# A new order for the layers of the last two tiles of a recommendation tower

## The chip, the cores and the metric

One Trainium2 chip; the kernel runs as one program on all 8 of its cores, each with its own 256 rows of the batch. No core talks to another. The metric is the device time of the slowest core in microseconds, median of several executions. Each core has TensorE (PE: matmuls, with weight loads beside them as PEld), VectorE (DVE), ScalarE (ACT), GpSimd (POOL) and SyncE (SP, which here only issues DMAs). Each engine works through its own queue in order; the engines wait for each other through semaphores.

## The reference

For each of 2048 rows, 39 embedding vectors of 16 numbers are looked up (x). Three layers of a compressed interaction network follow, then three dense layers. Cut to what matters:

```python
h = x                                              # (B, 39, 16)
for i in range(3):                                 # layer sizes 128, 128, 128
    out = relu(einsum('bfd,bgd,fgs->bsd', x, h, W[i]) + b[i])
    h, direct = (out[:, :64], out[:, 64:]) if i < 2 else (None, out)
    outs.append(direct)
z = sum(concatenate(outs, axis=1), axis=-1)        # (B, 256)
h = maximum(concatenate([z, dense_ctx], 1) @ W_top1 + b_top1, 0)   # 512
h = maximum(h @ W_top2 + b_top2, 0)                                # 256
y = h @ W_top3
```

## The kernel before, in words

**Tiles.** A core's 256 rows are cut into nine tiles: tiles 1 to 7 have 32 rows (512 columns, a row times its 16 components), tiles 0 and 8 have 16 rows (256 columns). `LAST` is 8. L1(7) stands for layer 1 of tile 7, and so on. Layers are counted from 0.

**A layer.** A layer is a contraction of products x times h with the weights into one accumulator bank of PSUM: acc0 for layer 0, acc1 for layer 1, acc2 for layer 2. Layer 0 has 7 chunks of up to 128 products, layers 1 and 2 have 20 each; the first ten chunks use the first half of h (H1_A or H2_A), the last ten the second half (H1_B or H2_B). `PLAN` groups the chunks into units. VectorE makes each unit's products (L572). Units are of three kinds. A "full" unit goes to TensorE in fp32 (L663; each chunk is two instructions in the trace). A split unit ("pool" or "own") is rounded to a shorter format by ScalarE (`round_z`, L762, tile z_hi); the rest z_lo = z - z_hi is made by GpSimd for "pool" units and by VectorE for "own" units (`make_lo`, L372). TensorE then takes two passes with z_hi (L652) and, some units later, one with z_lo (L640), the correction. Layer 1 has units 0 to 9, of which 4 (three chunks) and 8 (four chunks) are full; units 0 to 4 are its first ten chunks. Layer 2 has units 0 to 9 with 2, 5 and 8 full. Layer 0 has two split units and one full one.

**Between layers.** When a layer is accumulated, ScalarE adds the bias and applies relu (`finish`, L783 and L773, nine steps): eight steps copy four 32-row quarters each of the two halves of h into PSUM banks (H1 from layer 0, H2 from layer 1), where VectorE reads h; the ninth writes the half that goes to the output. `finish2` (L790) does layer 2. VectorE sums both over the 16 components (`sum_layers01`, `sum_layer2`, L584). Layer 0 of tile j reads h = x from a bank too, which ScalarE copies there (`copy_x`, L753). Three banks are shared in a ring for H1_A, H1_B, x, H2_A, H2_B (`h_place`).

**Order.** Every engine has the layers in the same order by hand: L0(0), then for each j: L1(j), L0(j+1), L2(j). For the last tile there is no L0(9): TensorE does L1(8), the first top layer for tiles 0 to 7 (`top_layer1(0)`, L686), then L2(8) with the second top layer (`top_layer2(0)`, L699) put in at three quarters of it, then the third top layer (L708) and all three for tile 8. ScalarE's nine `finish` steps of layer 1 stand partly in front of layer 2's roundings and partly between them (`FINISHES_AT_ONCE`, `LATE_FINISH`).

**Loads.** SyncE issues the loads of x for each tile: `load_base`, `load_pairs` (layer 0) once the layer 0 products of the tile before are made, `load_wide` (layers 1 and 2).

Of the kernel before, what the change touches and what calls it, by code (L numbers as in the profile page):

```python
# [165 lines left out]
assert len(split_units(1)) > max(COPY_X_AT, FINISH2_AT) and len(split_units(2)) == len(LATE_FINISH)  # L166
POOL_UNITS = count("pool", ORDER)


# [4 lines left out]

def unit_no(j, layer, u):

    kind = kind_of(plan_at(j, layer), u)
    if layer == 0:
        if j == 0:
            return count(kind, ORDER_FIRST[:u])  # L180
        j -= 1
    n = count(kind, ORDER_FIRST) + j * count(kind, ORDER) + count(kind, ORDER[:ORDER.index((layer, u))])
    if j == LAST and layer == 2:
        n -= count(kind, ORDER0)
    return n


def contractions(layer):

    order, owed = [], []  # L190
    for u, _, _ in units(layer):
# [4 lines left out]
    return order + [("lo", o) for o in owed]  # L196


def h_place(j, which):

    return (5 * j + which) % H_RING

# [29 lines left out]
def build(nc, t):  # L232
    with ExitStack() as ctx:
# [55 lines left out]
        h_bank = bank[3:6]  # L289
        spare, late = h_bank[h_place(LAST, X_AGAIN)], h_bank[h_place(LAST, H2_A)]  # L290
        top1_bank = (acc0[:, 0:ROWS], acc0[:, ROWS:2 * ROWS], spare[:, 0:ROWS], spare[:, ROWS:2 * ROWS])
        top2_bank = (acc1[:, 0:ROWS], acc1[:, ROWS:2 * ROWS])
        y_bank = late[0:1, 0:ROWS]
# [44 lines left out]
        def wide_of(j, t0, t1):  # L338

            return chunks_of(x_wide[:, j % WIDE_RING, :], j, t0, t1)  # L340

        def z_of(kind, n):
            return z_own[:, :, :] if kind == "own" else z_pool[:, n % Z_RING[kind], :, :]
# [12 lines left out]
        def wait_accumulated(eng, j, layer):  # L356

            p = plan_at(j, layer)
            _, u = contractions(p)[-1]
            eng.wait_ge(used[kind_of(p, u)], unit_no(j, layer, u) + 1)  # L360
# [43 lines left out]
        def _(pool):  # L404
# [18 lines left out]

            for j in range(TILES):
                los = [(l, u) for l, u in ORDER if kind_of(l, u) == "pool" and not (l == 0 and j == LAST)]
                if j + AHEAD < TILES:
                    pool.wait_ge(x_stored[j % AHEAD], 16 * in_slot(j, STORES))
                for i, (layer, u) in enumerate(los):
                    if not lo_on_vector(j + (layer == 0), layer, u):
                        make_lo(pool, j + (layer == 0), layer, u)  # L430
                    if j + AHEAD < TILES:
                        gather(j + AHEAD, gathers_at(j + AHEAD, i))

# [78 lines left out]
        def _(dve):  # L512
# [25 lines left out]

            def products(j, layer, owed=None):

                r = slice(0, P if layer else PAIR_ROWS)
                p = plan_at(j, layer)
                for u, c0, c1 in units(p):
                    if layer == 0 and c0 == first_pairs(j):
                        dve.wait_ge(pairs_loaded, 16 * PAIR_GROUPS * (j + 1))
# [54 lines left out]

            for j in range(TILES):
# [5 lines left out]
                if j < LAST:  # L607
                    dve.wait_ge(first_pairs_loaded, 16 * PAIR_GROUPS * (j + 2))
                    dve.wait_ge(x_again_made, j + 2)
                    owed = products(j + 1, 0, owed)  # L610
                if j:
                    sum_layer2(j - 1)
                    sum_layers01(j - 1)
                if owed:
                    make_lo(dve, *owed)
                owed = products(j, 2)
                if owed:
                    make_lo(dve, *owed)
            sum_layers01(LAST)
            sum_layer2(LAST)  # L620

        @block.tensor
        def _(pe):
            def contract(j, layer, acc, between=None):

                cols = slice(0, COLS[j])
                p = plan_at(j, layer)

                def operands(c):
# [37 lines left out]

                steps = {"full": whole, "hi": with_hi, "lo": with_lo}
                order = contractions(p)
                for i, (part, u) in enumerate(order):  # L670
                    if between and i == len(order) * 3 // 4:
                        between()
                    steps[part](*units(p)[u], final=((part, u) == order[-1]))

# [28 lines left out]
            def top_layer3(part):  # L703
# [6 lines left out]
                ins.then_inc(y_made, 1)  # L710

            pe.wait_ge(w0_added, 1)
# [6 lines left out]
            contract(0, 0, acc0)  # L719
            for j in range(TILES):  # L720
# [4 lines left out]
                contract(j, 1, acc1)  # L725
                if j == 0:
                    wait_weights(pe, [0])
                if j < LAST:
                    pe.wait_ge(out0, FINISHES * (j + 1))
                    contract(j + 1, 0, acc0)  # L730
                else:
                    pe.wait_ge(top_weights, 16 * 7)
                    top_layer1(0)
# [13 lines left out]
        def _(act):  # L747
# [17 lines left out]
            def finish(j, layer, step):  # L765

                acc, bias, done = (acc0, b0, out0) if layer == 0 else (acc1, b1, out1)
                cols = slice(0, COLS[j])
# [7 lines left out]
                if step == 0:  # L776
                    wait_accumulated(act, j, layer)
                if layer == 0 and step == QUARTERS and j:
                    wait_a_used(act, j - 1, 2)
                part, q = divmod(step, QUARTERS)  # L780
                h = h_bank[h_place(j, ((H1_A, H1_B), (H2_A, H2_B))[layer][part])]
# [4 lines left out]
            def finish2(j):  # L786
                wait_accumulated(act, j, 2)
                if j:
                    act.wait_ge(sums[1], j)
                nc.scalar.activation(direct2[:, 0:COLS[j]], acc2[:, 0:COLS[j]], ACT.Relu, bias=b2[:, :]).then_inc(out2, 1)  # L790

# [55 lines left out]
            w2_owed = [u for u, _, _ in units(2) if u not in W2_FIRST_UNITS]  # L847
            for j in range(TILES):
                for i, u in enumerate(split_units(1)):
                    if i == COPY_X_AT and j < LAST:  # L850
# [10 lines left out]
                if j < LAST:  # L861
                    for u in split_units(0):
                        round_z(j + 1, 0, u)
                if j == 0:
# [75 lines left out]
```

## Time and profile before

| | us |
|---|---|
| median of 3 runs | 370.95 (370.28 to 374.43) |
| the profiled execution | 369.83 |
| its span on the slowest core (core 1) | 368.3 |
| spans of the 8 cores | 362.1 to 368.3 |
| busy on core 1: TensorE, VectorE, GpSimd, ScalarE | 320.2, 283.9, 259.6, 243.8 |

The span runs from the first to the last instruction of a core; the execution's time also holds what lies around it, 1.5 us. The busy times are averages over the whole span: the first 40 us have little to do for TensorE, from 95 to 314 us six tiles pass at 36.5 us each, and the last 54 us are the end of tile 7, the half tile and the top layers.

### The profile page before, as it was taken

What the parts mean: (1) busy time and instruction counts of PE and PEld (TensorE: products, weight loads), DVE (VectorE), ACT (ScalarE), POOL (GpSimd) and SP (SyncE); (2) the same over time, 40 slices, a digit from 0 to 9 for tenths busy, and PEclk for the clock granted to TensorE, in tenths of its full rate; (3) what the DMA queues carried; (4) which work ended last, traced back from release to release, by engine and by line L of the source; (5) the groups of instructions that cost most, each with busy time, mean ns of one, the idle gap of its engine ahead of it and who ended that gap; (6) DMA issues with size and microseconds to landing.
All of it is one profiled execution on the core that took longest, in us unless ns stands there. A gap on an engine that the chain in (4) does not pass through costs nothing.

```text
span 368.3 us, 4948 instructions; the slowest of 8 cores (362.1 to 368.3 us)
## 1 busy us (share of the span) xinstructions
PE 320.2 (87%) x1201; PEld 214.8 (58%) x1201; DVE 283.9 (77%) x299; ACT 243.8 (66%) x368; POOL 259.6 (70%) x181
## 2 busy tenths in 40 slices
PE   0055099989999999999999999999999999799997
PEld 0043086756556655665566566656665666459686
DVE  1321199799799989998999899999989995985610
ACT  0520466974997499749975997599659965972911
POOL 4777038989799979997999798776856583754320
PEclk9995559999999999999999999999999999899997
DMA  7746289699679669945695839283922420000000
GB/s 200 198 92 124 80 195 223 111 186 190 103 189 210 117 142 198 216 83 135 140 193 82 181 75 205 47 189 74 214 40 78 85 58 2 0 1 3 0 0 2
DMA packets 22945, 42.89 MB, mean 116 GB/s; under 512 B 15445, under 2 KB 17710, under 8 KB 20818
## 3 DMA queue, kind: packets, MB, share of 16 engines
q1 hardware_dynamic: 17590, 38.29, 48.6%
q10 hardware_dynamic: 2767, 3.62, 3.4%
q0 software_dynamic: 2560, 0.66, 2.8%
q8 instruction: 11, 0.18, 0.2%
q14 instruction: 17, 0.14, 0.2%
HBM read 41.89 MB, written 0.97 MB: 116 GB/s over the span
## 4 chain that ended last, share of the span: by engine, by line
PE 68%; ACT 16%; issue 6%; another core or an unknown queue 3%; DMA 3%; DVE 2%; ACTq 1%; POOL 0%; DVEq 0%; POOLq 0%
PE bank L663 28%; PE bank L652 25%; PE bank L640 12%; ACT bank L783 9%; ACT z_hi_pool L762 5%; DMA embedding_rows<-in_tables,table_row 2%; DVE z_pool L572 2%; PE bank L699 2%; ACT w_hi L797 1%; PE bank L686 1%; DMA ids_and_starts<-in_ids_and_starts 1%; ACTq L396 1%; ACT direct L773 1%; ACT z_hi_own L762 1%
## 5 line engine op out<-in xcount | busy, mean ns | idle before, releaser
L372 POOL TENSOR_TENSOR z_lo_pool<-z_pool,z_hi_pool 128x1024 fp32r<-128x1024 f32 (+4 forms) x96 | 182.1, 1903 | 60.0 <-ACT z_hi_pool L762 51.2
L663 PE MATMUL bank<-z_full,w_full 128*128 128x512 f32 (+6 forms) x318 | 133.2, 555 | 0.0
L762 ACT ACTIVATE z_hi_pool<-z_pool 128x1024 fp32r<-128x1024 f32 (+4 forms) x98 | 82.6, 860 | 54.2 <-DVE z_pool L572 47.8
L783 ACT ACTIVATE bank<-bank,b 32x512 f32<-32x512 f32 (+1 forms) x144 | 85.9, 597 | 37.5 <-remote 18.8
L572 DVE TENSOR_TENSOR z_pool<-x_wide,bank 128x1024 f32<-128x1024 f32 (+2 forms) x90 | 83.7, 954 | 19.7 <-ACT bank L783 19.6
L409 POOL DMA_INDIRECT embedding_rows<-in_tables,table_row x80 | 76.9, 961 | 30.1 <-DVE z_lo_pool L372 14.3
L663 PEld LDWEIGHTS bank<-z_full,w_full 128*128 128x128 f32 (+3 forms) x318 | 60.6, 193 | 45.2 <-issue 40.3
L652 PE MATMUL bank<-z_hi_pool,w_hi 128*128 128x512 f32 (+5 forms) x169 | 72.1, 431 | 8.2 <-ACT z_hi_pool L762 7.6
L572 DVE TENSOR_TENSOR z_full<-x_wide,bank 128x1536 f32<-128x1536 f32 (+5 forms) x45 | 70.7, 1571 | 0.7 <-PE bank L663 0.7
L652 PE MATMUL bank<-z_hi_pool,w_lo 128*128 128x512 f32 (+5 forms) x169 | 62.7, 375 | 0.0
L640 PE MATMUL bank<-z_lo_pool,w_hi 128*128 128x512 f32 (+5 forms) x169 | 60.8, 428 | 0.3 <-POOL z_lo_pool L372 0.3
L372 DVE TENSOR_TENSOR z_lo_own<-z_own,z_hi_own 128x1024 fp32r<-128x1024 f32 (+4 forms) x53 | 50.4, 950 | 10.3 <-ACT z_hi_own L762 8.1
L572 DVE TENSOR_TENSOR z_own<-x_wide,bank 128x1024 f32<-128x1024 f32 (+2 forms) x45 | 41.3, 918 | 11.1 <-ACT bank L783 9.3
L652 PEld LDWEIGHTS bank<-z_hi_pool,w_hi 128*128 128x128 f32 (+2 forms) x169 | 32.5, 193 | 26.2 <-issue 21.8
L762 ACT ACTIVATE z_hi_own<-z_own 128x1024 fp32r<-128x1024 f32 (+4 forms) x53 | 42.6, 803 | 1.4 <-issue 0.2
L652 PE MATMUL bank<-z_hi_own,w_hi 128*128 128x512 f32 (+3 forms) x88 | 34.1, 390 | 10.5 <-ACT z_hi_own L762 10.4
L640 PEld LDWEIGHTS bank<-z_lo_pool,w_hi 128*128 128x128 f32 (+2 forms) x169 | 31.3, 190 | 15.1 <-issue 10.8
L652 PEld LDWEIGHTS bank<-z_hi_pool,w_lo 128*128 128x128 f32 (+2 forms) x169 | 32.8, 194 | 7.9 <-issue 3.9
L652 PE MATMUL bank<-z_hi_own,w_lo 128*128 128x512 f32 (+3 forms) x88 | 32.6, 373 | 0.0
L652 PEld LDWEIGHTS bank<-z_hi_own,w_hi 128*128 128x128 f32 (+1 forms) x88 | 16.9, 192 | 18.1 <-issue 15.9
L640 PE MATMUL bank<-z_lo_own,w_hi 128*128 128x512 f32 (+3 forms) x88 | 26.9, 370 | 0.0
L572 DVE TENSOR_TENSOR z_full<-x_pairs,bank 117x1536 f32<-117x1536 f32 (+2 forms) x11 | 15.5, 1413 | 11.7 <-issue 5.5
(38 smaller groups left out, 156.2 us busy)
## 6 DMA issues: line engine op xcount, KB each, us to landing
x_wide<-x_rows SPq DMA_DIRECT2D x28, 640.0 KB
x_pairs<-x_rows SPq DMA_DIRECT2D x21, 390.0 KB
x_pairs<-x_rows SPq DMA_DIRECT2D x21, 156.0 KB
top<-in_W ACTq DMA_DIRECT2D x2, 1280.0 KB
x_base<-x_rows SPq DMA_DIRECT2D x21, 78.0 KB
embedding_rows<-in_tables,table_row POOLq DMA_INDIRECT x80
x_wide<-x_rows SPq DMA_DIRECT2D x4, 320.0 KB
x_pairs<-x_rows SPq DMA_DIRECT2D x6, 195.0 KB
```

The lines of the kernel that those rows point to most:

```text
L372: eng.tensor_tensor(lo[r], z_of(kind, n)[r, m, cols], hi[r].bitcast(F32), ALU.subtract).then_inc(lo_made[kind], 1)
L396: return eng.dma_start(dram(j, row, [[DIM, n], [GATHER_FIELDS[j] * COLS[j], gathers], [1, DIM]]), src)
L409: pool.indirect_dma_start(out=rows[:, j % AHEAD, g * DIM:(g + 1) * DIM], out_offset=None, in_=t["tables"], in_offset=bass.IndirectOffsetOn ...
L572: nc.vector.tensor_tensor(out, fields, by, ALU.mult).then_inc(made[kind], 1)
L640: ins = nc.tensor.matmul(acc[:, cols], w_of[r, w, :], z[r, c - c0, :], start=False, stop=(final and c == c1 - 1))
L652: nc.tensor.matmul(acc[:, cols], part[layer][r, w, :], z_hi[kind][r, n % HI_RING[kind], c - c0, cols], start=(c == 0 and part is w_hi), st ...
L663: ins = nc.tensor.matmul(acc[:, cols], w_of, z_full[r, n % FULL_RING, c - c0, cols], start=(c == 0), stop=(final and c == c1 - 1))
L686: ins = nc.tensor.matmul(top1_bank[m][:, cols], w[:, m * P:(m + 1) * P], x, start=(i == 0), stop=(i == len(passes) - 1))
L699: ins = nc.tensor.matmul(top2_bank[m][:, cols], wt2[:, k, m * P:(m + 1) * P], act1[:, k, cols], start=(k == 0), stop=(k == steps - 1))
L762: nc.scalar.activation(z_hi[kind][r, n % HI_RING[kind], m, 0:COLS[j]], z_of(kind, n)[r, m, 0:COLS[j]], ACT.Copy).then_inc(hi_made[kind], 1)
L773: nc.scalar.activation(direct01[half, j % 2, cols], acc[HALF:P, cols], ACT.Relu, bias=bias[HALF:P, :]).then_inc(done, 1)
L783: nc.scalar.activation(h[q * QUARTER:(q + 1) * QUARTER, cols], acc[src, cols], ACT.Relu, bias=bias[src, :]).then_inc(done, 1)
```

## The change

The last two tiles (7, called `PREV`, and 8) leave the pattern. Instead of L1(7), L0(8), L2(7), L1(8), first top layer, L2(8) the order is: the first ten chunks of L1(7) (`HALF_A`, units 0 to 4), L0(8), the rest of L1(7) (`HALF_B`), L1(8), L2(7), L2(8). All engines follow it: VectorE's products, GpSimd's corrections (`SEGMENTS`), TensorE's contractions and ScalarE's roundings. The first top layer stands inside L2(8), ahead of the tenth of its 17 steps, and the second ahead of the sixteenth. Tile 8 accumulates layer 1 in acc0 and layer 2 in acc1 (`acc_of`), and the h banks of the two tiles are placed by a table (`H_TAIL`). ScalarE's `finish` steps are spread by tables: those of L0(8) behind the third rounding of the rest of L1(7) and into L1(8) (`TAIL_H1`, `TAIL_L1`), those of L1(7) inside L1(8) and L2(7) (`TAIL_L1`, `TAIL_L2`), those of L1(8) inside L2(7) and L2(8) (`TAIL_L2`, `TAIL_END`). `copy_x(8)` stands ahead of the third rounding of L1(7). The core of the diff:

```diff
+TOP1_AT, TOP2_AT = 9, 15
+TAIL_COPY_X_AT = 2
+TAIL_H1 = ((), (), (0, 1, 2, 3, 4), (5, 6))
+TAIL_L1 = ((("h1", 7), ("h1", 8)), (), (), (("h2", 0),), (("h2", 1),), (("h2", 2),), (("h2", 3),), (("h2", 4),))
+TAIL_L2 = ((("prev", 5),), (("prev", 6),), (("prev", 7),), (("prev", 8),),
+           (("last", 0), ("last", 1)), (("last", 2), ("last", 3)), (("last", 4),))
+TAIL_END = ((5,), (6,), (7, 8), (), (), (), ())
+TAIL_FINISH2_AT, TAIL_TOP1_AT = 4, 5
...
+PREV = LAST - 1
+HALF_A = [u for u, _, c1 in units(1) if c1 <= X_SLOTS]
+HALF_B = [u for u, c0, _ in units(1) if c0 >= X_SLOTS]
...
+H_TAIL = {(PREV, H1_A): RING7[0], (PREV, H1_B): RING7[1], (PREV, X_AGAIN): RING7[2], (LAST, H1_A): RING7[0],
+          (LAST, H1_B): RING7[2], (PREV, H2_A): RING7[1], (PREV, H2_B): RING7[0], (LAST, H2_A): RING7[2],
+          (LAST, H2_B): RING7[1]}
...
+            return (acc0, acc0, acc1)[layer] if j == LAST else (acc0, acc1, acc2)[layer]
... VectorE
+            owed = products(PREV, 1, None, HALF_A)
+            dve.wait_ge(first_pairs_loaded, 16 * PAIR_GROUPS * TILES)
+            dve.wait_ge(x_again_made, TILES)
+            owed = products(LAST, 0, owed)
+            owed = products(PREV, 1, owed, HALF_B)
+            sum_layer2(PREV - 1)
+            sum_layers01(PREV - 1)
+            owed = products(LAST, 1, owed)
+            owed = products(PREV, 2, owed)
+            sum_layers01(PREV)
+            owed = products(LAST, 2, owed, ALL[2][:-2])
+            sum_layer2(PREV)
+            owed = products(LAST, 2, owed, ALL[2][-2:])
... TensorE
+            pe.wait_ge(out1, FINISHES * PREV)
+            contract(PREV, 1, HALF_A)
+            pe.wait_ge(out0, FINISHES * LAST)
+            contract(LAST, 0)
+            contract(PREV, 1, HALF_B)
+            pe.wait_ge(out0, FINISHES * TILES)
+            contract(LAST, 1)
+            pe.wait_ge(out2, PREV)
+            contract(PREV, 2)
+            pe.wait_ge(out1, FINISHES * LAST)
+            pe.wait_ge(top_weights, 16 * 7)
+            contract(LAST, 2, between=((TOP1_AT, top_first_layer1), (TOP2_AT, top_first_layer2)))
... ScalarE
+            for i, u in enumerate(u for u in HALF_A if kind_of(1, u) != "full"):
+                if i == DIRECT0_AT:
+                    finish(PREV, 0, 2 * QUARTERS)
+                if i == TAIL_COPY_X_AT:
+                    copy_x(LAST)
+                round_z(PREV, 1, u)
+            for u in split_units(0):
+                round_z(LAST, 0, u)
+            for i, u in enumerate(u for u in HALF_B if kind_of(1, u) != "full"):
+                round_z(PREV, 1, u)
+                if i == 0:
+                    finish2(PREV - 1)
+                for step in TAIL_H1[i]:
+                    finish(LAST, 0, step)
+            for i, u in enumerate(split_units(1)):
+                round_z(LAST, 1, u)
+                for what, step in TAIL_L1[i]:
+                    finish(*((LAST, 0) if what == "h1" else (PREV, 1)), step)
+            for i, u in enumerate(split_units(2)):
+                round_z(PREV, 2, u)
+                for what, step in TAIL_L2[i]:
+                    finish(LAST if what == "last" else PREV, 1, step)
+            for i, u in enumerate(split_units(2)):
+                round_z(LAST, 2, u)
+                for step in TAIL_END[i]:
+                    finish(LAST, 1, step)
+                if i == TAIL_FINISH2_AT:
+                    finish2(PREV)
+                if i == TAIL_TOP1_AT:
+                    top1_relu(0)
             top2_relu(0)
             finish2(LAST)
```

## Rows read from the trace of the kernel before

**Rows 1.** View of cores: span and mean granted clock of two cores

```profile
core 1: 368.3 us, clock 0.953
...
core 3: 367.4 us, clock 0.992
```

**Rows 2.** Timeline of TensorE, core 1: start, us, operation, [idle before and releaser]

```profile
279.74 0.47 PE L652 MATMUL bank<-z_hi_pool,w_hi 128*128 128x512 f32 x1 [0.48 <-ACT z_hi_pool L762]
...
314.47 0.47 PE L652 MATMUL bank<-z_hi_pool,w_hi 128*128 128x512 f32 x1 [1.79 <-ACT z_hi_pool L762]
...
316.22 0.51 PE L652 MATMUL bank<-z_hi_pool,w_hi 128*128 128x512 f32 x1 [1.05 <-ACT z_hi_pool L762]
```

**Rows 3.** Windows of core 1: stretch, length, busy time per engine, granted clock, DMA

```profile
294.60:309.80 15.20, 15.20 (x55) 9.77 (x54) 14.28 (x15) 7.55 (x11) 10.81 (x6) 1.00 0.17 36
278.60:294.50 15.90, 15.42 (x53) 9.53 (x52) 15.18 (x15) 14.81 (x20) 10.28 (x5) 1.00 0.26 58
...
332.60:340.40 7.80, 7.80 (x55) 7.30 (x53) 5.26 (x9) 2.64 (x5) 3.42 (x4) 1.00 0.01 3
340.40:347.30 6.90, 6.47 (x25) 3.85 (x24) 4.09 (x8) 6.17 (x14) 3.22 (x3) 1.00 0.00 0
347.30:358.50 11.20, 11.17 (x69) 10.44 (x70) 3.52 (x6) 3.78 (x9) 2.55 (x3) 1.00 0.00 0
...
316.20:319.90 3.70, 3.68 (x7) 2.29 (x8) 3.69 (x5) 3.58 (x6) 3.62 (x2) 0.54 0.00 0
```

**Rows 4.** Chain that ended last, core 1: start, us, what

```profile
309.01 0.94 PE bank L640 x4
...
321.92 2.58 PE bank L663 x6
```

**Rows 5.** The same chain, core 3

```profile
308.89 0.94 PE bank L640 x4
320.31 2.58 PE bank L663 x6
```

**Rows 6.** The same chain, core 7

```profile
301.70 0.94 PE bank L640 x4
315.49 2.58 PE bank L663 x6
```

**Rows 7.** Timeline of ScalarE, core 1

```profile
293.82 2.01 ACT L762 ACTIVATE z_hi_pool<-z_pool 128x1024 fp32r<-128x1024 f32 x2
...
301.16 0.39 ACT L753 ACTIVATE bank<-x_base 117x256 f32<-117x256 f32 x1
...
310.04 3.32 ACT L783 ACTIVATE bank<-bank,b 32x512 f32<-32x512 f32 x5 [3.02 <-PE bank L640]
```

**Rows 8.** Timeline of VectorE, core 1

```profile
307.80 1.27 DVE L584 TENSOR_REDUCE tower<-direct 128x32 f32<-128x512 f32 x2
312.86 1.82 DVE L572 TENSOR_TENSOR z_pool<-x_wide,bank 128x512 f32<-128x512 f32 x2 [3.79 <-ACT bank L783]
```

**Rows 9.** ScalarE's groups by form, 241 us to the end: count, busy, mean ns, idle

```profile
L783 ACT ACTIVATE bank<-bank,b 32x512 f32<-32x512 f32 x35 | 22.6, 644 | 5.4 <-PE bank L640 4.6
L762 ACT ACTIVATE z_hi_pool<-z_pool 128x1024 fp32r<-128x1024 f32 x18 | 18.9, 1058 | 7.6 <-DVE z_pool L572 7.4
L762 ACT ACTIVATE z_hi_pool<-z_pool 128x512 fp32r<-128x512 f32 x14 | 8.7, 628 | 8.3 <-DVE z_pool L572 8.2
...
L783 ACT ACTIVATE bank<-bank,b 32x256 f32<-32x256 f32 x16 | 6.9, 431 | 3.7 <-PE bank L640 3.3
...
L762 ACT ACTIVATE z_hi_pool<-z_pool 128x256 fp32r<-128x256 f32 x3 | 1.2, 412 | 1.7 <-PE bank L640 1.5 <-DVE z_pool L572 0.3
```

**Rows 10.** Timeline of SyncE's queue, core 1: DMA issues

```profile
273.91 2.87 SPq L457 DMA_DIRECT2D x_pairs<-x_rows  x6
```

**Rows 11.** Timelines of ScalarE and TensorE at the end, core 1

```profile
355.74 0.81 ACT L814 ACTIVATE top<-bank,bt 128x240 f32<-128x240 f32 x2 [3.71 <-PE bank L699]
...
358.49 0.97 PE L708 MATMUL bank<-top,wt 128*1 128x240 f32 x4
```

More of the change, by code:

```diff
@@ L167, with number_units, contractions @@
 POOL_UNITS = count("pool", ORDER)
+assert len(split_units(0)) == 2
+PREV = LAST - 1
+HALF_A = [u for u, _, c1 in units(1) if c1 <= X_SLOTS]
+HALF_B = [u for u, c0, _ in units(1) if c0 >= X_SLOTS]
+ALL = [[u for u, _, _ in units(l)] for l in range(3)]
+SEGMENTS = ([(0, 0, ALL[0])] +
+            [seg for j in range(PREV) for seg in ((j, 1, ALL[1]), (j + 1, 0, ALL[0]), (j, 2, ALL[2]))] +
+            [(PREV, 1, HALF_A), (LAST, 0, ALL[0]), (PREV, 1, HALF_B), (LAST, 1, ALL[1]), (PREV, 2, ALL[2]),
+             (LAST, 2, ALL[2])])
 def gathers_at(j, i):
     return range(i * GATHERS[j] // POOL_UNITS, (i + 1) * GATHERS[j] // POOL_UNITS)
-def unit_no(j, layer, u):
[L177 to L188, printed above, removed]
+def number_units():
+    numbers, counted = {}, {}
+    for j, layer, us in SEGMENTS:
+        for u in us if plan_at(j, layer) != FIRST else [u for u, _, _ in units(FIRST)]:
+            kind = kind_of(plan_at(j, layer), u)
+            numbers[j, layer, u] = counted.get(kind, 0)
+            counted[kind] = numbers[j, layer, u] + 1
+    return numbers
+NUMBERS = number_units()
+def unit_no(j, layer, u):
+    return NUMBERS[j, layer, u]
+def contractions(layer, us):
     order, owed = [], []
-    for u, _, _ in units(layer):
+    for u in us:
         split = kind_of(layer, u) != "full"
@@ L196, in contractions @@
     return order + [("lo", o) for o in owed]
+RING7 = [(5 * PREV + k) % H_RING for k in range(H_RING)]
+H_TAIL = {(PREV, H1_A): RING7[0], (PREV, H1_B): RING7[1], (PREV, X_AGAIN): RING7[2], (LAST, H1_A): RING7[0],
+          (LAST, H1_B): RING7[2], (PREV, H2_A): RING7[1], (PREV, H2_B): RING7[0], (LAST, H2_A): RING7[2],
+          (LAST, H2_B): RING7[1]}
+FREE_AT_END = RING7[0]
 def h_place(j, which):
-    return (5 * j + which) % H_RING
+    return H_TAIL[j, which] if j >= PREV else (5 * j + which) % H_RING
 def lo_on_vector(j, layer, u):
@@ L340, in wide_of, with acc_of @@
             return chunks_of(x_wide[:, j % WIDE_RING, :], j, t0, t1)
+        def acc_of(j, layer):
+            return (acc0, acc0, acc1)[layer] if j == LAST else (acc0, acc1, acc2)[layer]
         def z_of(kind, n):
@@ L358, in wait_accumulated @@
             p = plan_at(j, layer)
-            _, u = contractions(p)[-1]
+            _, u = contractions(p, HALF_B if (j, layer) == (PREV, 1) else [u for u, _, _ in units(p)])[-1]
             eng.wait_ge(used[kind_of(p, u)], unit_no(j, layer, u) + 1)
@@ L422, in _ @@
                 pool.wait_ge(lo_made["pool"], EARLY_LO)
[L424 to L427, printed above, removed]
+            for j in range(TILES - AHEAD):
+                los = [(l, u) for l, u in ORDER if kind_of(l, u) == "pool"]
+                pool.wait_ge(x_stored[j % AHEAD], 16 * in_slot(j, STORES))
                 for i, (layer, u) in enumerate(los):
@@ L430, in _ @@
                         make_lo(pool, j + (layer == 0), layer, u)
-                    if j + AHEAD < TILES:
-                        gather(j + AHEAD, gathers_at(j + AHEAD, i))
+                    gather(j + AHEAD, gathers_at(j + AHEAD, i))
+            for j, layer, us in SEGMENTS[1 + 3 * (TILES - AHEAD):]:
+                for u in us:
+                    if kind_of(layer, u) == "pool":
+                        make_lo(pool, j, layer, u)
         @block.sync
@@ L537, in _, with products @@
             weights_lo(2, end=len(W2_FIRST_UNITS))
-            def products(j, layer, owed=None):
+            def products(j, layer, owed=None, us=None):
                 r = slice(0, P if layer else PAIR_ROWS)
@@ L543, in products @@
                 for u, c0, c1 in units(p):
+                    if us is not None and u not in us:
+                        continue
                     if layer == 0 and c0 == first_pairs(j):
@@ L599, in _ @@
             products(0, 0)
-            for j in range(TILES):
+            for j in range(PREV):
                 if j == 0:
@@ L606, in _ @@
                     weights_lo(2, first=len(W2_FIRST_UNITS))
[L607 to L610, printed above, removed]
+                dve.wait_ge(first_pairs_loaded, 16 * PAIR_GROUPS * (j + 2))
+                dve.wait_ge(x_again_made, j + 2)
+                owed = products(j + 1, 0, owed)
                 if j:
@@ L623, in _, with contract @@
         def _(pe):
-            def contract(j, layer, acc, between=None):
-                cols = slice(0, COLS[j])
+            def contract(j, layer, us=None, between=None):
+                cols, acc = slice(0, COLS[j]), acc_of(j, layer)
                 p = plan_at(j, layer)
+                all_units = [u for u, _, _ in units(p)]
+                us = us or all_units
                 def operands(c):
@@ L668, in contract @@
                 steps = {"full": whole, "hi": with_hi, "lo": with_lo}
-                order = contractions(p)
+                order = contractions(p, us)
                 for i, (part, u) in enumerate(order):
-                    if between and i == len(order) * 3 // 4:
-                        between()
-                    steps[part](*units(p)[u], final=((part, u) == order[-1]))
+                    for at, insert in between or ():
+                        if i == at:
+                            insert()
+                    steps[part](*units(p)[u], final=((part, u) == order[-1] and us[-1] == all_units[-1]))
             def top_layer1(part):
@@ L718, in _ @@
                                  start=True, stop=True)
-            contract(0, 0, acc0)
-            for j in range(TILES):
+            contract(0, 0)
+            for j in range(PREV):
                 if j:
@@ L777, in finish @@
                     wait_accumulated(act, j, layer)
-                if layer == 0 and step == QUARTERS and j:
+                if layer == 0 and step == QUARTERS and 0 < j < LAST:
                     wait_a_used(act, j - 1, 2)
+                if (j, layer, step) == (PREV, 1, QUARTERS):
+                    wait_a_used(act, LAST, 1)
+                if (j, layer, step) == (LAST, 1, QUARTERS):
+                    wait_a_used(act, PREV, 2)
                 part, q = divmod(step, QUARTERS)
@@ L847, in _ @@
             w2_owed = [u for u, _, _ in units(2) if u not in W2_FIRST_UNITS]
-            for j in range(TILES):
+            for j in range(PREV):
                 for i, u in enumerate(split_units(1)):
-                    if i == COPY_X_AT and j < LAST:
+                    if i == COPY_X_AT:
                         copy_x(j + 1)
```

41 lines of the change are left out of this document (19 added, 22 removed).

## The prediction

> **What bounds the kernel now.** I read the view of cores first: the slowest core is core 1 with 368.3 us, and core 3 of the same die is within 0.9 us of it [rows 1]. So what core 1 gains counts only down to the next core. Then the timeline of TensorE, for the places where it waits: it starts L2(7) at 314.47 after 1.79 us of idleness, so it had ended L0(8) at 312.68, and it stops again for 1.05 us before the second unit, both times for a rounded product (z_hi) of ScalarE [rows 2]. A tile in the steady part has only the second of these stops, and 0.48 us of it [rows 2]. The windows show the rest: TensorE is busy throughout L1(7), and throughout L2(6) but for that 0.48 us; L1(8) takes 7.8 us, the first top layer 6.9 us of which 0.43 is idle, L2(8) with the second top layer 11.2 us [rows 3]. So TensorE bounds, and what can be won by a new order is its idleness and whatever follows from that.
>
> Something follows: from 316.2 to 319.9 the granted clock is 0.54 of full speed, so mostly the lower level, 1.2 GHz [rows 3]. The chains price it. On core 1, 12.91 us lie between the start of the last four passes of L1(7) (309.01) and the first long full unit of L2(7) (321.92) [rows 4]; on core 3 11.42 us (308.89 to 320.31) [rows 5], with the same two stops. The clock costs 1.5 us. On the other six cores the same stretch takes from 12.9 us to the 13.8 of core 7 [rows 6], so core 3 is the exception.
>
> Why the stop? L0(8) has half as many columns, so it hides only half as much of the chain from the last pass of L1(7) to the first rounded product of L2(7). ScalarE waits for TensorE until 310.04 and makes five copies in 3.32 us [rows 7]; VectorE, idle for 3.79 us, starts L2(7) at 312.86 [rows 8].
>
> **The change, part by part.** The arithmetic is the same: no instruction is added or removed, and no DMA moves; SyncE's queue is unchanged.
>
> *L2(7) behind L1(8).* TensorE now has 7.8 us of other work (L1(8)) between L1(7) and L2(7), where it had 2.9 us (L0(8)) [rows 2, 3]. This removes the stop at L2(7) if the chain fits. I work it from T1, the end of L1(7). The chain on ScalarE up to the second rounding of L2(7), which is the tight one: six copies of h2(7) at 0.64, the roundings of L1(8)'s units 5, 6, 7, 9 at 0.63, 0.41, 0.63, 0.41, then L2(7)'s units 0 and 1 at 0.63 and 1.06 [rows 9]. Sum: 3.84 + 2.08 + 1.69 = 7.6 us, and twelve gaps of 0.03 us (five copies of 0.64 take 3.32, [rows 7, 9]) make 8.0. VectorE's share adds about 0.3, since unit 9 must wait for a correction that waits for a rounding: 8.3. TensorE wants that rounding at T1 + 7.8 + 0.46 (the first unit's two passes) = 8.26. So the stop shrinks from 2.84 to a few tenths; I take 0.2, against the 0.48 of a steady tile. Bounds: 0 if ScalarE's pieces fall between VectorE's, 0.8 if each of the four roundings waits 0.2 us for its product.
>
> *L1(8) behind the rest of L1(7).* Its h1 comes from L0(8), which now ends earlier, with half of L1(7) (7.5 us) to hide nine copies of 0.43 us [rows 9]. ScalarE can begin them as soon as L0(8) ends, near 305, and needs four to let VectorE begin (1.8 us). VectorE is the later one: the same L1(7) products, L0(8) products and two sums, in another order, end as before at 309.07 [rows 8]. TensorE reaches L1(8) at 294.6 + 15.2 + 2.9 = 312.7 [rows 2, 3]. VectorE and ScalarE are 3.6 us ahead: nothing lost. The cover would be gone if h1 came 5 us later; then L1(8) would start with a stop like that of L2(7) before.
>
> *L0(8) in the middle of L1(7).* Its products now begin near 297 instead of 305. Their loads were issued at 273.9 [rows 10], 23 us ahead; nothing. But the copy of x (0.39 us [rows 7]) now stands behind two roundings of L1(7)'s first half, where ScalarE paces TensorE: the roundings of units 1 and 2 end at 295.83 [rows 7], and TensorE, which starts at 294.6 and has three chunks of 0.46 us ahead (two passes each; L1(7)'s 15.2 us are 39 such passes of 0.23 and seven full chunks of 0.88) before unit 2, wants the second at 296.0. The next unit is as tight. So about 0.4 us is lost here (0.2 if the first piece's slack holds, 0.4 if none). finish2(6) leaves its place too, but only TensorE's L2(7) waits for it, 9 us later.
>
> *L2(8) behind L2(7), the top layers inside it.* h2(8) is copied during L2(7), 15 us before L2(8): the 0.43 us of idleness in front of L2(8) [rows 3] goes. The first top layer moves from in front of L2(8) to behind unit 6 of it. It needs the layer-2 sums of tile 7: finish2(7) follows the end of L2(7), some 0.7 us on ScalarE (a copy of 512 columns [rows 9]) behind a rounding, then a sum of 0.65 us (two take 1.27 [rows 8]): ready by about 2.8 us after L2(7), and TensorE arrives after 4.0 us (by L1(8)'s 7.8 us, which are 39 passes of 0.12 for its split chunks and seven full chunks of 0.44, the 19 passes and four full chunks ahead of it). Nothing.
>
> *The end.* Before, the second top layer's relu (0.81 us from 355.74) lay under a full unit, and the third top layer began 358.49 [rows 11]. Now only the last two corrections (0.5 us) stand between, so the third layer begins about 0.15 us late; finish2(8), behind the relu, still makes its sum by the time the third layer is through. Cost 0.2; bounds 0 and 0.5.
>
> **Sum.** TensorE's own work from 294.6: L1(7) 15.2, L0(8) 2.9, L2(7) 15.9 (a steady layer with its 0.48 stop), L1(8) 7.8, first top layer 6.5, L2(8) with the second 11.2: 59.5 us [rows 2, 3]. Before it took 358.5 - 294.6 = 63.9. Difference 4.4: 2.4 of idleness beyond a steady tile, 1.5 of clock, 0.4 in front of L2(8), rounded. New: 0.4 (x copy) + 0.2 - 0.48 (stop of L2(7)) + 0.2 (end) = 0.3. Gain 4.1 us on core 1: 364.2. Core 3 has no clock to regain: 367.4 - 2.6 = 364.8, now the slowest [rows 1]. The profiled execution's time was 369.83, 1.5 above its span, so 366.3; the median shown, 370.95, is 1.1 above that execution. Which core is slowest varies, so I place the forecast between 366.3 and 367.4: 366.8.
>
> **A rule against it.** The row of 316.2 to 319.9 says that two stops of 1.79 and 1.05 us came just ahead of the lower level [rows 2, 3]. The Trainium skill (TensorE: Matmul & The Clock Gate, "Why this matters for your kernels") lets only longer gaps than these two lower the clock. By that rule the 1.5 us isn't owed to the stop and needn't come back; the trace, with seven cores of eight against one, speaks for the stop. The same page ("Loop structure matters more than you think") wants all contraction steps of one output back to back, which the split of L1(7) breaks.
>
> **The rivals.**
> *The clock doesn't come back* (0.16). The lower level falls elsewhere in the tail, or the slowest core is one that never had it. For: core 3. Gain 2.6: 368.3.
> *A new wait takes the place of the old* (0.15). ScalarE's queue is in order, and copies of h2(7) that wait for TensorE stand in front of L1(8)'s roundings. If VectorE weren't 3.6 us ahead at T1, each of the four roundings would wait for a product, and TensorE with it; at 0.7 to 1 us each that is 3 to 4 us, and a lowered clock can follow. Against: VectorE's end at 309.07 [rows 8]. About no change: 370.5.
> *Slower: the narrow layers run at the lower clock* (0.08). If the broken contraction leaves TensorE at 1.2 GHz in L0(8), L1(8) and L2(8), their passes take twice as long: 2.9 + 7.8 + 7.9 = 18.6 us more at most. From 4.1 us of such work on the gain is gone, from 7.8 us on the kernel is over 1% slower. With L0(8) and L1(8) alone: 370.95 - 4.1 + 10.7 = 377.6. Against: L1(8) already runs at a granted clock of 1.00 with the same narrow passes [rows 3]; nothing in its operands changes.
>
> **How the numbers follow.** The forecast (gain 3 to 5 us, 365.9 to 368) has 0.61. About 1% (3.7 us) is what a measurement here can tell from no change. Of the forecast 0.55 lies beyond that, 0.06 within; the two rivals without a clear gain add 0.31 to "within": 0.37. Slower 0.08. The range runs from 365.0 (all stops gone, nothing at the end, and the fastest run shown as base) to 370.0, which takes in the clock rival and the better part of the new wait.
>
> **What would show it.** Right: TensorE idle under 0.5 us at the start of L2(7) and none in front of L2(8); the granted clock 1.00 from L0(8) to the end of L2(8); the third top layer some 4 us earlier on core 1; VectorE starting L1(8) 3 us or more before TensorE. Wrong: a stop of 1 us or more at L1(8) or L2(7), ended by a rounding; a stretch at the lower clock behind the split of L1(7); or a first top layer that waits for its sums.

## The result and the profile after

| | before | after |
|---|---|---|
| median of 21 runs each | 372.38 us | 368.52 us |
| ratio, 95% interval | | 0.9921 (0.9895 to 0.9947) |
| span of the slowest core in the profiled execution | 368.3 (core 1) | 366.6 (core 2) |
| start of L1(7) to start of the third top layer, the 8 cores | 62.4, 63.8 to 63.9 (six cores), 64.8 | 61.0 to 61.1 (all) |

The kernel is faster by 0.8%, 2.9 us, where 4.1 us at 1.1% was forecast. The ratio leaves out disturbed executions, which the medians don't. The last line is the better measure of the change: it covers just the reordered stretch, and hardly differs between cores. What comes before it (gathers, first tiles) and behind it differs between the cores by more than the change is worth: in the kernel before L1(7) starts between 287.3 and 294.6 us by core, and in both kernels 7.1 to 9.6 us lie between the third top layer for tiles 0 to 7 and that for tile 8.

The view of cores after, for two cores (answers to [rows 1]):

```profile
core 2: 366.6 us, clock 0.951
core 3: 365.3 us, clock 0.960
```

The timeline of TensorE after, core 2 (answers to [rows 2] and, in the last line, [rows 11]):

```profile
295.72 0.47 PE L708 MATMUL bank<-z_hi_pool,w_hi 128*128 128x512 f32 x1 [0.24 <-ACT z_hi_pool L835]
...
320.26 0.40 PE L708 MATMUL bank<-z_hi_pool,w_hi 128*128 128x512 f32 x1
320.51 0.40 PE L708 MATMUL bank<-z_hi_pool,w_lo 128*128 128x512 f32 x1
321.88 0.47 PE L708 MATMUL bank<-z_hi_pool,w_hi 128*128 128x512 f32 x1 [0.97 <-ACT z_hi_pool L835]
...
354.95 0.97 PE L765 MATMUL bank<-top,wt 128*1 128x240 f32 x4 [0.23 <-ACT top L891]
```

The first line is the unit behind the copy of x: a stop of 0.24 us. L2(7) starts at 320.26 without the 1.79 us of before, but stops for 0.97 us at its second unit. The third top layer waits 0.23 us. These three are all the stops that the view of core 2 marks between the start of L1(7) and the third top layer: 1.44 us instead of 3.3.

The windows of core 2 after (answers to [rows 3]): L1(7)'s first half, the rest of L1(7), L1(8), L2(7), L2(8) with both top layers, and what follows.

```profile
293.90:301.90 8.00, 7.76 (x28) 4.83 (x27) 7.38 (x9) 3.88 (x6) 6.03 (x3) 1.00 0.25 51
...
304.70:312.30 7.60, 7.60 (x29) 4.93 (x28) 7.50 (x11) 6.86 (x15) 4.36 (x4) 1.00 0.01 2
312.30:320.30 8.00, 7.92 (x55) 7.38 (x54) 6.59 (x11) 6.22 (x12) 4.60 (x6) 1.00 0.00 0
320.30:336.80 16.50, 15.53 (x55) 9.59 (x54) 13.83 (x17) 12.35 (x20) 11.75 (x7) 1.00 0.00 1
336.80:355.00 18.20, 17.85 (x94) 14.46 (x93) 6.07 (x10) 6.39 (x14) 4.67 (x4) 1.00 0.00 1
355.00:366.60 11.60, 9.14 (x48) 8.01 (x48) 0.42 (x1) 2.21 (x9) 0.00 (x0) 0.63 0.01 2
```

The granted clock is 1.00 up to 355, where the kernel before fell to 0.54 in L2(7) [rows 3]. It falls only behind the third top layer, and so it does on all eight cores.

Where the difference lies, stage by stage (core 1 before, core 2 after, in us):

| stage | before | forecast | after |
|---|---|---|---|
| L1(7) and L0(8) | 18.1 | 18.5 | 18.4 |
| L1(8) | 7.8 | 7.8 | 8.0 |
| L2(7), from the end of what stands ahead of it | 19.9 | 15.6 | 16.5 |
| L2(8), first and second top layer, up to the third | 18.1 | 17.9 | 18.2 |
| sum | 63.9 | 59.8 | 61.0 |

Of the 1.2 us missing against the forecast 0.9 lie in L2(7).

### The profile page after: what moved, and what is told of

The parts are those of the page before. It is cut to its first block, busy times and chain, and to the rows that moved or that the text cites. A ratio compares the mean times of both kernels' runs of the same rounds, so it can differ in the third digit from the quotient of the medians.

```text
span 366.6 us, 4950 instructions; the slowest of 8 cores (359.0 to 366.6 us)
## 1 busy us (share of the span) xinstructions
PE 322.0 (88%) x1201; PEld 217.3 (59%) x1201; DVE 283.7 (77%) x299; ACT 243.7 (66%) x368; POOL 260.1 (71%) x181
## 4 chain that ended last, share of the span: by engine, by line
PE 57%; ACT 18%; issue 11%; DVE 6%; DMA 3%; another core or an unknown queue 2%; POOL 1%; ACTq 1%; SPq 1%; DVEq 0%; POOLq 0%
PE bank L719 22%; PE bank L708 20%; PE bank L696 10%; ACT bank L860 9%; ACT z_hi_pool L835 6%; DVE z_pool L612 3%; PE bank L743 3%; DMA embedding_rows<-in_tables,table_row 2%; PE bank L756 2%; ACT z_hi_own L835 2%; ACT direct L846 1%; POOL embedding_rows L445 1%; DVE z_full L612 1%; DVE z_lo_own L408 1%
## 5 line engine op out<-in xcount | busy, mean ns | idle before, releaser
L408 POOL TENSOR_TENSOR z_lo_pool<-z_pool,z_hi_pool 128x1024 fp32r<-128x1024 f32 (+3 forms) x96 | 182.1, 1905 | 59.2 <-ACT z_hi_pool L835 51.9
L835 ACT ACTIVATE z_hi_pool<-z_pool 128x1024 fp32r<-128x1024 f32 (+3 forms) x98 | 82.9, 859 | 53.7 <-DVE z_pool L612 51.4
L696 PE MATMUL bank<-z_lo_pool,w_hi 128*128 128x512 f32 (+5 forms) x169 | 60.5, 427 | 0.4 <-POOL z_lo_pool L408 0.3
L784 PE MATMUL bank<-z_pool 117*128 117x256 f32 x10 | 4.5, 633 | 19.3 <-DMA x_rows<-embedding_rows 19.3
```

The costliest lines, as they stand in the source:

```text
L408: eng.tensor_tensor(lo[r], z_of(kind, n)[r, m, cols], hi[r].bitcast(F32), ALU.subtract).then_inc(lo_made[kind], 1)
L696: ins = nc.tensor.matmul(acc[:, cols], w_of[r, w, :], z[r, c - c0, :], start=False, stop=(final and c == c1 - 1))
L835: nc.scalar.activation(z_hi[kind][r, n % HI_RING[kind], m, 0:COLS[j]], z_of(kind, n)[r, m, 0:COLS[j]], ACT.Copy).then_inc(hi_made[kind], 1)
```

## The experiments

The stretch from L1(7)'s start to the third top layer ("the stretch") is the measure in all of them; the ratios are to the kernel before on the same chip.

**1. Does the old stop cost the clock?** The kernel before, with matmuls in the idle time that nothing reads:

```diff
+                if j == LAST - 1:
+                    for _ in range(4):
+                        nc.tensor.matmul(acc2[:, 0:2 * P], w_full[2][:, 0, :], w_full[2][:, 0:2, :], start=True, stop=True)
                 contract(j, 2, acc2, ...
```

> The kernel before, with four fp32 matmuls of 256 columns (1.8 us of work that nothing reads) put into the idle time in front of L2(7), into the accumulator that L2(7) overwrites. Nothing else moves; the wait of L2(7) stays as long as it was. Theory: the lower clock behind that place comes from the idle time. Then the granted clock stays at 1.00 on all cores, the chain from the last passes of L1(7) to the first long full unit of L2(7) takes 11.4 us on every core instead of 12.9, and the ratio to the kernel before is about 0.996. Rival: the clock falls for another reason (gaps as short as these don't lower it): 12.9 us, ratio 1.000.

Measured: the stretch takes 62.4 us on all eight cores, ratio 0.9954 (0.9919 to 0.9988). Core 1's timeline, its chain, and a window:

```profile
312.24 1.89 PE L742 MATMUL bank<-w_full 128*128 128x256 f32 x8
...
315.95 0.47 PE L652 MATMUL bank<-z_hi_pool,w_hi 128*128 128x512 f32 x1 [1.05 <-ACT z_hi_pool L765]
```

```profile
308.74 0.94 PE bank L640 x4
320.16 2.58 PE bank L663 x6
```

```profile
314.00:322.00 8.00, 6.88 (x23) 4.04 (x23) 7.89 (x9) 7.73 (x13) 6.73 (x4) 1.00 0.00 0
```

The useless work only takes the place of the idleness: L2(7) starts no earlier, and the second stop of 1.05 us is still there. But the clock stays at 1.00 on all cores, and the chain takes 11.42 us instead of 12.91 [rows 4]. So the idle time took the clock on seven cores of eight, and on these 1.5 of the change's 2.9 us is this. Core 3, which had kept the clock, gains only 1.3 us in the stretch (62.36 to 61.04). The Trainium skill (TensorE: Matmul & The Clock Gate, "Why this matters for your kernels") lets only longer gaps than these lower the clock; here it fell behind stops of 1.79 and 1.05 us, and the measurement decides.

**2. Does the place of the copies matter?** The changed kernel with the first five copies of h2(7) together behind L1(8)'s last rounding:

```diff
-TAIL_L1 = (..., (("h2", 0),), (("h2", 1),), (("h2", 2),), (("h2", 3),), (("h2", 4),))
+TAIL_L1 = (..., (), (), (), (), (("h2", 0), ("h2", 1), ("h2", 2), ("h2", 3), ("h2", 4)))
```

> The changed kernel with the first five copies of h2(7) taken out of their places between L1(8)'s roundings and put together behind its last one. Theory 1 (ScalarE's queue sets the stop): the copies begin near 317 instead of 312.5 and the first products of L2(7) wait for four of them, so TensorE stops about 1.1 us at the first unit of L2(7) and 1.3 us at the second: 2.4 us in all, 62.4 us from L1(7) to the third top layer. If such a stop also takes the clock, another 1.5 us on the cores where it falls: 63.9 us, and the gain over the kernel before is gone. Rival (the spreading of the copies doesn't matter, L1(8) alone hides them): no change, 61.0 us.

Measured: 62.8 us on one core, 64.0 to 65.1 on the others; ratio 1.0016 (0.9974 to 1.0059). Core 2's timeline and a window:

```profile
320.23 0.47 PE L708 MATMUL bank<-z_hi_pool,w_hi 128*128 128x512 f32 x1 [1.83 <-ACT z_hi_pool L835]
321.98 0.77 PE L708 MATMUL bank<-z_hi_pool,w_hi 128*128 128x512 f32 x1 [1.05 <-ACT z_hi_pool L835]
```

```profile
319.40:327.00 7.60, 5.72 (x15) 3.77 (x16) 7.49 (x8) 7.13 (x10) 6.05 (x3) 0.78 0.00 1
```

The old stops are back almost to the digit (1.79 and 1.05 before), 2.9 us in all where theory 1 had 2.4, and the clock falls behind them on all cores but the one at 62.8 us. With the copies in one block the new order of layers gains nothing over the kernel before: the order alone is not enough. The new places of the copies without the new order were not run.

**3. Is half of L1(7) needed as cover for h1(8)?** The split moved behind unit 8:

```diff
-HALF_A = [u for u, _, c1 in units(1) if c1 <= X_SLOTS]
-HALF_B = [u for u, c0, _ in units(1) if c0 >= X_SLOTS]
+HALF_A = [u for u, _, c1 in units(1) if c1 < WIDE_CHUNKS]
+HALF_B = [u for u, _, c1 in units(1) if c1 == WIDE_CHUNKS]
-TAIL_H1 = ((), (), (0, 1, 2, 3, 4), (5, 6))
+TAIL_H1 = ((0, 1, 2, 3, 4, 5, 6),)
```

> The changed kernel with L1(7) split behind its unit 8 instead of unit 4: only unit 9 stands between L0(8) and L1(8). Theory: the half of L1(7) is the cover for the copies of h1(8). Without it TensorE has 0.7 us of work behind L0(8), while nine copies of 0.43 to 0.47 us stand in ScalarE's queue and L1(8) waits for all nine: a stop of about 4 us at L1(8), 65.3 us from L1(7) to the third top layer, 66.8 where the clock falls too. Rival: VectorE and ScalarE are far enough ahead to hide them anyway: 61 us.

Measured: 66.7 to 67.0 us on every core, ratio 1.0111 (1.0043 to 1.018). Core 0:

```profile
315.85 0.55 PE L708 MATMUL bank<-z_hi_own,w_hi 128*128 128x256 f32 x1 [4.17 <-ACT direct L846]
```

```profile
315.90:324.00 8.10, 8.10 (x40) 7.59 (x41) 6.34 (x11) 6.34 (x12) 4.77 (x5) 0.67 0.00 0
```

The stop of 4.17 us ends with the ninth copy ("direct"), as the theory had it, and the lower clock follows on all cores. So the half of L1(7) is the cover.

**4. Must the first top layer stand inside L2(8)?**

```diff
-TOP1_AT, TOP2_AT = 9, 15
+TOP1_AT, TOP2_AT = 0, 15
```

> The changed kernel with the first top layer in front of L2(8), where the kernel before had it, instead of inside. Theory: there it waits for tile 7's layer-2 sums, ready 4.0 us after L2(7) ends (finish2 behind a rounding of L2(8), then the sum); TensorE does 0.6 us of it and stops for 3.4: 64.4 us from L1(7) to the third top layer, 65.9 where the clock falls. Rival: the place of the top layer doesn't matter: 61 us.

Measured: 68.4 to 70.0 us, ratio 1.0159 (1.0097 to 1.0221). Core 1, timeline and windows:

```profile
340.02 0.64 PE L743 MATMUL bank<-top 16*128 16x240 f32 x2 [1.47 <-ACT direct L846]
340.58 0.67 PE L743 MATMUL bank<-tower,top 128*128 128x240 f32 x2
342.52 0.99 PE L743 MATMUL bank<-tower,top 128*128 128x240 f32 x2 [1.27 <-DVE tower L624]
...
351.95 0.75 PE L708 MATMUL bank<-z_hi_pool,w_hi 128*128 128x256 f32 x1
```

```profile
338.50:342.50 4.00, 1.29 (x5) 0.60 (x5) 3.33 (x5) 3.51 (x7) 2.02 (x2) 1.00 0.01 4
342.50:350.00 7.50, 7.48 (x16) 4.19 (x16) 0.00 (x0) 0.81 (x2) 0.00 (x0) 0.51 0.00 0
350.00:354.00 4.00, 4.00 (x14) 3.14 (x13) 0.00 (x0) 0.81 (x2) 0.00 (x0) 0.50 0.00 0
354.00:358.00 4.00, 4.00 (x20) 3.75 (x19) 2.74 (x4) 0.63 (x1) 1.28 (x1) 0.71 0.00 0
358.00:365.50 7.50, 7.28 (x44) 6.68 (x43) 0.00 (x0) 0.59 (x2) 1.28 (x1) 1.00 0.00 0
```

The stops came where they were expected, 1.47 us for the last copy of h2(8) and 1.27 for the sum, 2.74 in all and not 3.4. The price of the clock was far off. Behind the second stop TensorE worked through the rest of the top layer without a pause, and still the clock stayed at 0.5 until about 356, some 4 us after L2(8) had started (351.95). Against the changed kernel this core lost 8.9 us, 6.2 more than the two stops; by core the clock cost 4.7 to 6.2 us, where 1.5 was expected.

**5. What is the new stop of 0.97 us?** Two copies of h2(7) taken out from in front of L2(7)'s second rounding:

```diff
-TAIL_L1 = (..., (("h2", 3),), (("h2", 4),))
-TAIL_L2 = ((("prev", 5),), (("prev", 6),), (("prev", 7),), (("prev", 8),),
+TAIL_L1 = (..., (("h2", 3),), ())
+TAIL_L2 = ((), (("prev", 4), ("prev", 5)), (("prev", 6), ("prev", 7)), (("prev", 8),),
```

> The changed kernel with two of ScalarE's copies of h2(7) (quarters 5 and 6, steps 4 and 5) moved from in front of the second rounding of L2(7) to behind it; steps 6, 7 and 8 stay in the same order behind. Theory 1: the stop of 0.97 us at the second unit of L2(7) is ScalarE's queue, two copies of 0.65 us ahead of the rounding. Then the stop falls to about 0.2 us (VectorE makes that product by 319.8, the rounding takes 1.06, TensorE wants it near 320.7), and the stretch from the start of L1(7) to the third top layer falls from 61.0 to 60.3 us. Theory 2 (rival): VectorE's product is what is late; then the stop stays at 0.9 to 1.0 us. The time against the kernel before: 0.990 by theory 1, 0.992 by theory 2; the trace decides.

Measured: 61.6 to 61.7 us on all cores, 0.6 more than the changed kernel; ratio 0.993 (0.9896 to 0.9964). Core 2:

```profile
321.79 0.47 PE L708 MATMUL bank<-z_hi_pool,w_hi 128*128 128x512 f32 x1 [0.26 <-ACT z_hi_pool L835]
...
324.21 0.47 PE L708 MATMUL bank<-z_hi_pool,w_hi 128*128 128x512 f32 x1 [0.40 <-ACT z_hi_pool L835]
...
326.17 0.47 PE L708 MATMUL bank<-z_hi_own,w_hi 128*128 128x512 f32 x1 [0.57 <-ACT z_hi_own L835]
```

ScalarE's roundings of L2(7)'s first two units in the same run, core 2:

```profile
319.45 0.63 ACT L835 ACTIVATE z_hi_pool<-z_pool 128x512 fp32r<-128x512 f32 x1 [0.18 <-DVE z_pool L612]
320.58 1.06 ACT L835 ACTIVATE z_hi_pool<-z_pool 128x1024 fp32r<-128x1024 f32 x1 [0.50 <-DVE z_pool L612]
```

The stop itself fell to 0.26, as theory 1 had it, so the two copies were what it waited for. But units 3 and 4 now wait, and the stretch is 0.6 us longer, not 0.7 shorter. In both kernels all copies up to step 7 stand ahead of unit 4's rounding. Moved behind unit 1's, two of them leave ScalarE idle in front of it, where it waits for VectorE: 0.18 and 0.50 us, which the changed kernel filled with copies. Neither theory had that.

**6. Three edits against the three stops.** The copies two and two in ScalarE's gaps, the copy of x behind the first half's roundings, the second top layer two steps earlier:

```diff
-TOP1_AT, TOP2_AT = 9, 15
+TOP1_AT, TOP2_AT = 9, 13
-TAIL_L1 = ((("h1", 7), ("h1", 8)), (), (), (("h2", 0),), (("h2", 1),), (("h2", 2),), (("h2", 3),), (("h2", 4),))
-TAIL_L2 = ((("prev", 5),), (("prev", 6),), (("prev", 7),), (("prev", 8),),
+TAIL_L1 = ((("h1", 7), ("h1", 8)), (), (), (("h2", 0), ("h2", 1)), (), (), (("h2", 2), ("h2", 3)), ())
+TAIL_L2 = ((), (("prev", 4), ("prev", 5)), (("prev", 6), ("prev", 7)), (("prev", 8),),
...
-                if i == TAIL_COPY_X_AT:
-                    copy_x(LAST)
                 round_z(PREV, 1, u)
+            copy_x(LAST)
```

> The changed kernel with three edits: the copies of h2(7) grouped two and two in the gaps where ScalarE waits for VectorE in L1(8), and the later ones behind the second rounding of L2(7); the copy of x behind the four roundings of L1(7)'s first half; the second top layer two steps earlier in L2(8) (in front of its last rounded unit). If the three stops (0.24, 0.97, 0.23 us) are each due to the order of ScalarE's queue, all three go: 61.0 falls to 59.6 us and the ratio to the kernel before to about 0.988. Rival: TensorE is held by VectorE or GpSimd right behind ScalarE, so that half or more of the 1.44 us comes back as stops elsewhere: 60.3 us or more.

Measured: 60.4 to 60.5 us on all cores, ratio 0.9897 (0.9835 to 0.996). Core 2:

```profile
322.61 0.47 PE L708 MATMUL bank<-z_hi_pool,w_hi 128*128 128x512 f32 x1 [0.39 <-ACT z_hi_pool L835]
...
324.58 0.47 PE L708 MATMUL bank<-z_hi_own,w_hi 128*128 128x512 f32 x1 [0.57 <-ACT z_hi_own L835]
```

All three stops are gone, but 0.96 us came back at units 3 and 4. That is the rival's time (60.3 us or more), though these stops too are ended by ScalarE's roundings. A second measurement of the same kernel:

> The three edits again, to have more runs of them beside the next candidate: 60.4 to 60.5 us from L1(7) to the third top layer on every core. The time is about 0.6 us under the changed kernel, less than its measurement can tell: ratio to the kernel before 0.990 to 0.992.

It gave 60.4 to 60.5 us again, ratio 0.993 (0.9894 to 0.9966). The trace shows 0.6 us less than the changed kernel on every core; the times can't tell the two apart. The changed kernel itself, measured beside other runs:

> The changed kernel as it is, on the same chip as the three others, to compare with them: 61.0 us from L1(7) to the third top layer on every core, ratio to the kernel before 0.992.

It gave 61.0 to 61.1 us, 0.994 (0.9892 to 0.9989).

**7. Can the copies go behind unit 4?** Two ways to place the second half's copies in the kernel of three edits:

```diff
-TAIL_L2 = ((), (("prev", 4), ("prev", 5)), (("prev", 6), ("prev", 7)), (("prev", 8),),
+TAIL_L2 = ((), (("prev", 4),), (("prev", 5),), (("prev", 6), ("prev", 7), ("prev", 8)),     # first
+TAIL_L2 = ((), (("prev", 4),), (("prev", 5), ("prev", 6)), (("prev", 7), ("prev", 8)),      # second
```

> The kernel with three edits, and the copies of the second half of h2(7) (steps 5 to 8) placed later still: one behind the rounding of L2(7)'s unit 1, one behind unit 3, the others behind unit 4, in front of VectorE's unit 6 that reads them. With three edits the stop at unit 1 was gone, but 0.39 and 0.57 us came back at units 3 and 4. Theory: ScalarE's queue is full from the end of L1(7) to unit 4, and each copy placed ahead of a rounding that TensorE wants costs its 0.65 us. Then these two stops go too: 59.5 us from L1(7) to the third top layer, ratio to the kernel before 0.987. Rival: VectorE is the next in line (it waits for these copies before unit 6), and the stop moves on to unit 6: 60.1 to 60.4 us.

> The kernel with three edits, with the copies of the second half of h2(7) between its two earlier placements: step 4 behind the rounding of unit 1, steps 5 and 6 behind unit 3, steps 7 and 8 behind unit 4. Theory: up to unit 4 ScalarE's queue sets the pace, so the stop at unit 3 (0.39 us) goes and that at unit 4 stays near 0.5 us; step 7 ends 0.6 us later, which VectorE's unit 6 still bears. Then 59.8 us from L1(7) to the third top layer, 0.6 under the three edits. Rival: VectorE's unit 6 is already tight, and the 0.6 us comes back behind it (as where steps 6 to 8 all stood behind unit 4: 61.1 us): 60.4 us or more.

Measured: 61.1 us for both, ratios 0.9915 (0.9856 to 0.9975) and 0.9958 (0.9914 to 1.0001). VectorE's wait in front of unit 6 in the first (core 2), and TensorE's stops later in it:

```profile
322.72 1.22 DVE L612 TENSOR_TENSOR z_pool<-x_wide,bank 128x1024 f32<-128x1024 f32 x1 [2.18 <-ACT bank L860]
```

```profile
334.27 0.71 PE L696 MATMUL bank<-z_lo_pool,w_hi 128*128 128x512 f32 x2 [0.39 <-POOL z_lo_pool L408]
...
337.21 0.35 PE L708 MATMUL bank<-z_hi_own,w_hi 128*128 128x256 f32 x1 [0.48 <-ACT z_hi_own L835]
```

The rivals were right in kind, though the first, with 60.1 to 60.4 us, still had it too low. VectorE waits 2.18 us for a copy (2.19 in the second) and is late with the rest of L2(7); GpSimd's corrections, and through them TensorE, pay at its end. In none of the places tried do the copies cost nothing.

## Why the prediction was right in kind and too high in size

**What bounds.** As read: TensorE's idleness at L2(7), and the clock that it takes. Experiment 1 settles the second: 1.5 us, as the comparison with core 3 gave.

**L2(7) behind L1(8): the term that was mis-sized.** The prediction let the stop shrink "from 2.84 to a few tenths" and took 0.2, with bounds of 0 and 0.8. It was 0.97, outside them. ScalarE after, core 2:

```profile
311.87 0.60 ACT L835 ACTIVATE z_hi_own<-z_own 128x512 fp32r<-128x512 f32 x1
312.54 0.64 ACT L860 ACTIVATE bank<-bank,b 32x512 f32<-32x512 f32 x1
314.07 0.63 ACT L835 ACTIVATE z_hi_pool<-z_pool 128x512 fp32r<-128x512 f32 x1 [0.90 <-DVE z_pool L612]
...
316.33 0.58 ACT L835 ACTIVATE z_hi_own<-z_own 128x512 fp32r<-128x512 f32 x1
...
318.24 0.42 ACT L835 ACTIVATE z_hi_pool<-z_pool 128x256 fp32r<-128x256 f32 x1 [0.67 <-DVE z_pool L612]
318.68 0.64 ACT L860 ACTIVATE bank<-bank,b 32x512 f32<-32x512 f32 x1
...
320.68 1.06 ACT L835 ACTIVATE z_hi_pool<-z_pool 128x1024 fp32r<-128x1024 f32 x1
```

From the end of L1(7) (312.28, where TensorE starts L1(8)) to the end of the second rounding of L2(7) (321.74) it is 9.5 us; less the two waits, 0.90 and 0.67, it is 7.9, so the copies and roundings took the 8.0 us that were summed up. But for VectorE's share 0.3 us was taken, and it was 1.57. VectorE after, core 2, shows why:

```profile
308.72 0.42 DVE L612 TENSOR_TENSOR z_own<-x_wide,bank 128x256 f32<-128x256 f32 x1
...
312.64 0.69 DVE L408 TENSOR_TENSOR z_lo_own<-z_own,z_hi_own 128x512 fp32r<-128x512 f32 x1 [0.32 <-ACT z_hi_own L835]
...
317.07 0.69 DVE L408 TENSOR_TENSOR z_lo_own<-z_own,z_hi_own 128x512 fp32r<-128x512 f32 x1 [1.09 <-PE bank L696]
317.68 2.14 DVE L612 TENSOR_TENSOR z_pool<-x_wide,bank 128x256 f32<-128x256 f32 x3
```

VectorE stands 1.09 us before it makes unit 7's correction (317.07). The view names TensorE, but TensorE's own pass on unit 7 starts at 317.05 too: both had waited for ScalarE's rounding of unit 7, which ended at 316.91 behind two copies. Then ScalarE waits 0.67 us for VectorE's unit 9. The 0.90 us has the same form one round earlier: VectorE waits 0.32 us for ScalarE's rounding of unit 3 (ended at 312.47), makes that unit's correction, and only then the product of unit 5 for which ScalarE stands. Each of the two queues is in order, and they wait for each other in turn. The prediction saw this only for unit 9; it had VectorE 3.6 us ahead and took that lead as enough, though it is a lead over TensorE, and ScalarE needs the products earlier than TensorE does. This is the rival of the new wait, in part: two of its four roundings waited, although VectorE had the lead that was held against it.

**L1(8) behind the rest of L1(7).** Right: VectorE starts L1(8) at 308.72, 3.6 us ahead of TensorE (312.28), and the view marks no stop at it. Experiment 3 shows the price without the cover: 4.17 us, more than the stop of L2(7) before that the prediction likened it to.

**The copy of x.** In place, 0.24 us instead of 0.4, within the bounds.

**The top layers.** No stop, but both sides came about 1 us later than forecast: the sums of tile 7 were ready 4.0 us after L2(7)'s end, not 2.8, and TensorE wanted them about 5 us after it, not 4.0. Experiment 4 shows what the room is worth.

**The end.** 0.23 us, forecast 0.2.

**The clock.** 1.00 throughout, so neither the rival in which it doesn't come back nor the one in which narrow layers run at 1.2 GHz came true. Splitting L1(7)'s contraction cost nothing in the clock: it is 1.00 in both halves. The good loop that the Trainium skill shows (TensorE: Matmul & The Clock Gate, "Loop structure matters more than you think") runs all steps of one result in a row with its matmuls back to back; the split left TensorE's matmuls back to back, but for the 0.24 us.

**The sum.** 0.8 us of the missing 1.2 are the mis-sized stop. 0.2 us in L1(8) stand at unit 7, whose pass at 317.05 waited for the same rounding as VectorE. 0.3 us in L2(8) stand at its unit 4: the pass starts 0.40 us after the correction before it (338.41 to 338.81), where in the kernel before it was 0.11 (349.03 to 349.14), and ScalarE's rounding of that unit ended at 338.67. The sum, built from stages of the kernel before, held neither.

Of the signs named beforehand, the clock at 1.00, VectorE's 3.6 us and TensorE without a stop in front of L2(8) came; idleness under 0.5 us at the start of L2(7) did not. The third top layer came 3.6 us earlier on core 1 (358.49 to 354.91), not 4, and 0.7 of that lies ahead of the stretch. The time was forecast at 366.8 and came at 368.5; against the base measured beside it, 372.4, a gain of 4.1 would have meant 368.3, but the ratio gives 2.9. The chance of 0.55 for more than 1% went to the wrong side of its line. That 368.5 lies between 365.0 and 370.0 says little by itself: the rival in which the clock doesn't come back had named 368.3, almost the measured time, and it is the trace that rules it out.

## What to carry to other kernels

Where a short last tile no longer hides the chain between two layers, another tile's layer can, but here only with the copies that the in-order queue makes for the next layer put where the layer in between doesn't need that queue; with five of them in a block the whole gain was gone. Working out such a chain, sum the waits of the two queues for each other, not only the work of the fuller one: a lead over the last engine isn't a lead over the middle one. And an idle stretch can have two prices, its own length and the clock after it; the second was about half of what the change gained here.

## What the runs showed of the hardware that was not expected

Stops of 1.79 and 1.05 us with two passes between them were followed by the lower clock on seven of eight cores; with the first one filled by useless matmuls on none of eight. On core 1 of the kernel before, the stretch at the lower clock in L2(7) was some 3.7 us long [rows 3]; on core 1 of experiment 4 it ran from the second stop at 342.5 through the rest of the first top layer and into L2(8), to about 356, though TensorE was busy for 11.48 of the 11.5 us from 342.5 to 354. The same layer run directly behind other matmuls kept 1.00 in the kernel before [rows 3] and after. Why the clock stayed low for so long there was not tried.
